# Routing steps first in the engines' orders of a four-layer decoder

## The chip, the cores and the metric

The kernel runs on one core of a Trainium2 chip. The metric is the device time of one execution in microseconds; lower is better. The core has five engines with an instruction stream each: TensorE (PE, matrix products), VectorE (DVE), ScalarE (ACT), GpSimd (POOL) and SyncE (SP, which issues DMAs). An engine runs its own instructions strictly in the order in which they were put down, and waits for another engine by a semaphore.

## The reference, cut to what matters

Four sequences of 512 tokens with 128 features go through 12 blocks, each in the form `x = layernorm(x + block(x))`: attentions of 16 heads, a linear and a quantized block, an MLP, and three blocks of experts.

```
x = ln(x + L0_attn) ; ln(x + L0_xattn) ; ln(x + L0_ffn)         # attentions, linear, quantized
x = ln(x + L1_attn) ; ln(x + L1_xattn(ctx, mask)) ; ln(x + L1_ffn)   #  8 experts, best 1
x = ln(x + L2_attn) ; ln(x + L2_xattn(ctx))       ; ln(x + L2_ffn)   # 16 experts, best 2
x = ln(x + L3_attn) ; ln(x + L3_xattn(ctx))       ; ln(x + L3_ffn)   # 31 experts, best 3, and a shared one

cross attention:  softmax(q k^T * scale, masked) v,  q: 512 tokens, k and v: 77 context rows
experts:  aff = softmax(x @ Wr + br); vals, idx = top_k(aff, K); sum over the K picks of vals * expert[idx](x)
```

The three blocks of experts need a routing: for each token its experts and gates, and for each expert the list of its tokens.

## The kernel before, in words

The program is a row of stages: a cast of the weights; **segment 1** (everything up to the first routing, all four sequences interleaved); the experts of layer 1; **segment 2** (up to the second routing); the experts of layer 2 and a group attention; **segment 3** (the last cross attention and the third routing); the experts of layer 3. The experts of a layer can start only when the tokens of all four sequences are routed. The last job of each sequence in a segment is a cross attention (named L1c in segment 1, L2x in segment 2, L3c in segment 3), and behind it its route. I call the sequences units u0 to u3, and the last stretch of a segment, in which the routes of u0 to u2 stand among the steps of later units' attention, **tail A** (segment 1, 970 to 1056 us), **tail B** (segment 2, 1660 to 1765 us) and **tail C** (segment 3, 2208 to 2320 us).

A cross attention takes its 16 heads in four groups g0 to g3. Its steps, with their lines:

- `max`: scores into the PSUM buffers psM on PE (L1536; with the mask, L1483, in L1c), and their row maxima on DVE (L1896). A sequence has 8 such steps. Step n waits on PE until DVE has taken step n-2, since there are two pairs of psM banks.
- `split` on DVE (L1912), `rows` on PE (L1642) with a copy on ACT and a DMA: the maxima become rows of the operands, and all `exp` steps of the sequence wait for them.
- `exp`: scores on PE (L1567) and the exponential on ACT (L1755), 4 heads at a time; `values` on PE (L1587); `gather` on PE (L1022, input o_raw), `share` on DVE (L1922, L1929, divides by the sums), `turn` on PE (L1022, input ot), `out` on PE (L1028, L1031).
- `post_a` on DVE (L1963, L1817, L1820: residual sum and statistics), `root` on POOL, `post_b` on DVE (L1828: the norm), `back` on PE (L1022, input xt: the transpose for the next job).

A route of one unit has these steps: `logits` on PE (L1702, L1708), `pick_a` on DVE (L2003, L2005; ahead of the first one six memsets, L1163), `soft` on ACT (L1777), `pick_b` on DVE (L1172 to L1202: the top-k), `ranks` on PE (L1209 to L1213), `slots` on DVE (L1229 to L1279), `label`, `stage` and `scatter` on POOL, `pages` on DVE (L1286 to L1317). In segment 3 the routing scratch lies in k_stack.

Steps that PE puts into PSUM take one of the two banks psA and psB (`OPENS`, L152). A bank is free again when the step that reads it has been done: for `gather` this is `share`, for `out` it is `post_a`.

**What sets the order.** The order of each engine's steps is computed before the program is built. `Plan.count` (L652) is a list scheduler: it holds for each engine the list of steps not yet placed, estimates with costs of its own when each could start, takes the engine whose next step starts first, and places it. Which step an engine takes is decided by `first_of` (L695): the earliest in its list that is ready when the engine is free, or else the one that starts soonest. **Fillers** come out of the same pass (L716 to L733): where the plan sees PE idle for about 1 us or more it puts dummy matmuls (128x512 bf16, L1597) into the PSUM bank that came free first. Nobody reads them. In the program a filler waits for that bank to be free (`since(pe, x_free[b], free)`), and then runs its whole count, whether PE would have been idle then or not:

```
if fills:
    b = min(closed, key=lambda b: bank_free[b])
    self.order["PE"].append(("fill", None, b, frees[b], fills))
```

A `max` step of a cross attention is two items in the plan's list, and the first does nothing on PE (`if not c.wide and b == 0: continue`), so that a gap in front of it is filled for both items one after the other.

Of the kernel before, what the change touches and what calls it, by code (L numbers as in the profile page):

```python
# [149 lines left out]


OPENS = ("q", "k", "v", "rq", "rk", "rows", "gather", "turn", "out", "back", "hidden", "logits", "ranks")  # L152


def pair_and_half(c, g, j):
# [29 lines left out]
class Plan:  # L185
# [347 lines left out]
    def opens(self, item):  # L533

        task, x = item[0:2]
        if task == "values":
            return item[2] == 0 and (item[3] == 0 or not x.job.att.split_values)
        return task in OPENS or (task == "local" and x.att.local)

# [115 lines left out]
    def count(self):  # L655
# [10 lines left out]
        waiting = {}  # L666
# [5 lines left out]
        free = {engine: 0.0 for engine in self.order}  # L672
# [8 lines left out]
        def ready(engine, item):  # L681

            if (engine, item) not in begin_at:
                if any(a not in ended for a in after[engine, item]):
                    return None
                begin_at[engine, item] = max([ended[a] + hop(a[0], engine) for a in after[engine, item]], default=0.0)
            at = begin_at[engine, item]
            if item[0] == "root" and self.roots.get((item[1], item[2])) != rooted:
                return None
            if engine == "PE" and self.opens(item):  # L690
                unused = [f for f in bank_free if f is not None]
                at = max(at, min(unused)) if unused else None
            return at

        def first_of(engine):  # L695

            found = None
            for i, item in enumerate(waiting[engine]):
                at = ready(engine, item)
                if at is None:  # L700
                    continue
                at = max(at, free[engine])
                if found is None or at < found[0] - 0.12:
                    found = (at, i)
                if found[0] <= free[engine]:
                    break
            return found

        while any(waiting.values()):
            found = [(first_of(engine), engine) for engine in waiting if waiting[engine]]  # L710
            assert any(f for f, _ in found), {engine: left[:2] for engine, left in waiting.items()}
            (at, i), engine = min((x for x in found if x[0]), key=lambda x: x[0][0])
            item = waiting[engine].pop(i)
# [2182 lines left out]
```

How the kernel before makes its waits and increments, by code:

```python
def since(eng, sem, n):  # L78
    if n > 0:
        eng.wait_ge(sem, n)
# [827 lines left out]
            @block.sync  # L909
# [2 lines left out]
                sp.dma_start(mask_f, io["masks"]).then_inc(loads, 16)  # L912
                sp.dma_start(mask_q_i, io["mask_q"]).then_inc(loads, 16)
                sp.dma_start(mask_k_i, io["mask_k"]).then_inc(loads, 16)
                sp.dma_start(w_q8_i, io["w_q8"]).then_inc(loads, 16)
                sp.dma_start(e_b2[:], io["e_b2"]).then_inc(loads, 16)
                sp.dma_start(ctxT[:], io["ctxT"]).then_inc(loads, 16)
                sp.dma_start(pack[:, 0:FIRST_W], io["pack"][:, 0:FIRST_W]).then_inc(loads, 16)
                for b in range(B):
                    sp.dma_start(xt[:, b], io["x"].rearrange("b (t p) d -> p b t d", p=P)[:, b]).then_inc(loads, 16)
                sp.wait_ge(cast, 3)
                for hb in range(2):
                    for k in range(K_SLOTS):
                        sp.dma_start(k_stack[64 * hb + R_BIAS:64 * hb + R_MAX, k],
                                     zeros_bf[:].unsqueeze(1).to_broadcast([3, H // 2, S])).then_inc(zeroed, 16)
                    for k in range(C_SLOTS):
                        sp.dma_start(kc_stack[64 * hb + R_BIAS:64 * hb + R_MAX, k],
                                     zeros_bf[:, 0:SC].unsqueeze(1).to_broadcast([3, H // 2, SC])).then_inc(zeroed, 16)
                sp.wait_ge(zeroed, 16 * 2 * (K_SLOTS + C_SLOTS))
                sp.wait_ge(loads, 16 * 12)
```

## Time and profile before

| | us |
|---|---|
| runs | 2477.29, 2493.87, 2493.05 (median 2493.05) |
| profiled execution | 2486.54 |
| its span, first to last instruction | 2484.6 |
| TensorE's mean granted clock | 0.892 of 2.4 GHz |

The profile is of one execution, which ran 6.5 us under the median of the three timed runs and inside their range. The three tails together are 303 us of the span, 12%; the rest is earlier blocks and the experts. In the profile a busy time of PE counts fillers like any other matmul, so PE's 85% is no measure of useful work. In a timeline, the brackets behind a row say how long the engine had been idle before it and which instruction of which engine ended the wait.

### The profile page before, as it was taken

The numbers are of one execution on the slowest core, as the hardware profiler recorded it, in microseconds if no ns is written. First come the engines' busy times: TensorE is split into PE (matmuls) and PEld (weight loads), VectorE is DVE, ScalarE is ACT, GpSimd is POOL, SyncE is SP. The second block draws the span as 40 slices with busy tenths as digits, with TensorE's granted clock in tenths as the row PEclk, the third lists the DMA queues.
The fourth block names the chain that finished last, engine by engine and source line by source line (L and its number), as shares of the span: only waits on it lengthen the run. The fifth ranks groups of instructions, "written<-read, shape, count | busy, mean of one in ns | idle before, by whom it ended". The sixth has DMA issues, their size and how long they took to land. (4 is left out here: it accounts for less than half of the span.)

```text
span 2484.6 us, 44836 instructions
## 1 busy us (share of the span) xinstructions
PE 2100.0 (85%) x15577; PEld 1056.6 (43%) x15608; DVE 1537.5 (62%) x3533; ACT 1161.9 (47%) x2248; POOL 607.7 (24%) x951
## 2 busy tenths in 40 slices
PE   4799999997799999886999999888596998788482
PEld 1133355443323334473555444443494344334362
DVE  5678766657888855546566655545366776447445
ACT  1377765572167765231465566662143443151141
POOL 4102102113421102243121111214241000215563
PEclk8799999898889999986898989888797999898696
DMA  4500111110101100071111000100492000100374
GB/s 147 191 27 27 28 40 31 29 30 1 49 16 30 41 18 17 14 250 54 37 32 34 23 22 12 34 22 27 161 342 78 1 1 1 45 17 27 87 196 146
DMA packets 135676, 148.34 MB, mean 60 GB/s; under 512 B 30033, under 2 KB 120593, under 8 KB 134174
## 3 DMA queue, kind: packets, MB, share of 16 engines
q1 hardware_dynamic: 97374, 100.77, 13.7%
q10 hardware_dynamic: 30272, 28.60, 3.6%
q0 software_dynamic: 7808, 16.10, 1.8%
q8 instruction: 127, 2.08, 0.4%
q14 instruction: 95, 0.78, 0.1%
HBM read 72.42 MB, written 26.99 MB: 40 GB/s over the span
## 5 line engine op out<-in xcount | busy, mean ns | idle before, releaser
L1896 DVE TENSOR_REDUCE maxima<-psM 128x2 f32<-128x1024 f32 (+4 forms) x640 | 678.1, 1081 | 349.0 <-PE psM L1544 131.1
L1755 ACT ACTIVATE probs<-psE 128x512 f32<-128x512 f32 (+2 forms) x1248 | 699.6, 584 | 408.1 <-PE psE L1567 190.9
L1567 PE MATMUL psE<-q_stack,k_stack 53*128 53x512 bf16 (+3 forms) x1152 | 372.1, 360 | 44.5 <-ACT probs L1755 35.1
L1544 PE MATMUL psM<-k_stack,q_stack 51*128 51x512 bf16 (+3 forms) x1280 | 353.4, 351 | 9.2 <-DVE maxima L1896 5.9
L1567 PEld LDWEIGHTS psE<-q_stack,k_stack 53*128 53x128 bf16 x1152 | 98.0, 94 | 242.1 <-ACT probs L1755 155.3
L2464 POOL DMA_INDIRECT by_token<-probs,y_slot x148 | 141.7, 958 | 130.2 <-DVE probs L2408 113.8
L1544 PEld LDWEIGHTS psM<-k_stack,q_stack 51*128 51x128 bf16 x1280 | 102.7, 98 | 165.4 <-issue 89.4
L1474 PE MATMUL psM<-masks_bf,ident_bf 64*128 64x128 bf16 (+2 forms) x832 | 156.1, 270 | 5.2 <-DMA k_stack<-k_parts 5.1
L1474 PE MATMUL psE<-masks_bf,ident_bf 64*128 64x128 bf16 (+2 forms) x960 | 156.2, 248 | 0.0
L2082 POOL TENSOR_SCALAR pool_t<-mean_var 128x4 f32<-128x4 f32 x60 | 14.9, 248 | 576.4 <-DVE mean_var L1820 572.5
L1587 PE MATMUL psB<-probs,values 128*32 128x256 f32 (+3 forms) x1728 | 154.3, 429 | 1.4 <-ACT probs L1755 0.9
L1587 PE MATMUL psA<-probs,values 128*32 128x256 f32 (+3 forms) x1600 | 149.1, 445 | 2.8 <-ACT probs L1755 1.7
L2352 ACT COPY probs<-psE 128x128 f32<-128x128 f32 x148 | 39.2, 265 | 172.3 <-PE psE L2286 169.4
L1060 POOL CAST k_parts<-work 128x512 bf16<-128x512 f32 (+2 forms) x29 | 12.5, 433 | 404.1 <-issue 238.7
L1567 PE MATMUL psE<-q_stack,kc_stack 53*77 53x512 bf16 x256 | 98.0, 437 | 13.2 <-ACT probs L1755 12.1
L1474 PEld LDWEIGHTS psE<-masks_bf,ident_bf 64*128 64x128 bf16 x960 | 93.9, 98 | 28.4 <-issue 3.8
L2286 PE MATMUL psE<-pack,probs 128*128 128x128 f32 x148 | 45.2, 306 | 71.8 <-DMA probs<-sorted 71.6
L1060 POOL CAST q_parts<-work 128x512 bf16<-128x512 f32 x36 | 22.1, 613 | 340.6 <-DVE work L1850 201.5
L1597 PE MATMUL psB<-masks_bf,ident_bf 128*128 128x512 bf16 x356 | 91.5, 412 | 15.2 <-DVE ot L1929 8.1
L1597 PE MATMUL psA<-masks_bf,ident_bf 128*128 128x512 bf16 x329 | 85.2, 412 | 12.3 <-DVE yt L1963 4.2
L1474 PEld LDWEIGHTS psM<-masks_bf,ident_bf 64*128 64x128 bf16 x832 | 81.2, 101 | 28.4 <-issue 14.9
L2404 DVE TENSOR_SCALAR y_slot<-probs,pack 128x1 int32<-128x1 int32 x148 | 31.7, 214 | 87.0 <-PE psA L2311 47.7
(508 smaller groups left out, 3736.4 us busy)
## 6 DMA issues: line engine op xcount, KB each, us to landing
q_stack<-q_parts SPq DMA_DIRECT2D x432, 64.0 KB
values<-experts_dram SPq DMA_DIRECT2D x40, 514.0 KB, 4.9
q_stack<-experts_dram SPq DMA_DIRECT2D x79, 128.5 KB, 3.2
k_stack<-k_parts SPq DMA_DIRECT2D x156, 64.0 KB
probs<-sorted ACTq DMA_DIRECT2D x148, 65.0 KB, 4.6
hid<-experts_dram SPq DMA_DIRECT2D x15, 514.0 KB, 4.8
work<-experts_dram SPq DMA_DIRECT2D x15, 514.0 KB, 4.8
sorted<-hid ACTq DMA_DIRECT2D x7, 1024.0 KB, 10.7
```

Of the source, the lines that this page charges most:

```text
L1060: me.mark(engine.tensor_copy(out[:, 0, 0:n], src[:, 0:n]))
L1474: last = nc.tensor.matmul(view, ident_bf[lo:lo + 64, side, 0:view.shape[0]], both[lo:lo + 64, side, at:at + wide].unsqueeze(1) .to_broadca ...
L1544: out, len(heads), keys, lo, max_mask(c, t), lambda i, to, start, stop: nc.tensor.matmul(to, q_stack[lo:lo + R_MAX, job.a % Q_SLOTS, pair_ ...
L1567: lambda h, to, start, stop: nc.tensor.matmul(to, ks[lo:lo + R_END, pairs[h], k * P:k * P + c.kn], q_stack[lo:lo + R_END, job.a % Q_SLOTS, ...
L1587: last = nc.tensor.matmul(x_bank[b][32 * j:32 * j + 32, q0:q1], vs[:, k, 2 * pair + hb, :], probs[:, (e.key0 + k) % 2, j, q0:q1], start=k ...
L1597: nc.tensor.matmul(x_bank[b][:, :], ident_bf[:, 0, :], masks_bf[:, 0, 0:S], start=True, stop=True)
L1755: nc.scalar.activation(probs[0:c.kn, m % 2, heads[0]:heads[-1] + 1, q0:S], psE[0:c.kn, n % 2, 0:len(heads) * (S - q0)].rearrange("p (h q) ...
L1896: nc.vector.tensor_reduce(top, psM[:, at:at + len(banks), 0:per * keys].rearrange("p b (h k) -> p b h k", h=per), AX_X, ALU.max, negate=Tr ...
L2286: nc.tensor.transpose(psE[:, i % 2, 0:P], x_in[:, i % X_SLOTS, 0:D], ident).then_inc(t_full, 1)
L2352: nc.scalar.copy(x_turned[:, i % 2], psE[:, i % 2, 0:P]).then_inc(t_taken, 1)
L2404: me.mark(nc.vector.tensor_scalar(y_slot[:, i % Y_SLOTS, :], x_in[:, i % X_SLOTS, D + 1:D + 2].bitcast(I32), col("ids", i % (B * QT), i % ...
L2464: nc.gpsimd.indirect_dma_start(by_token, bass.IndirectOffsetOnAxis(ap=y_slot[:, i % Y_SLOTS, :], axis=0), y_out[:, i % Y_SLOTS], None).the ...
```

## The change

A tuple of the routing steps' names is added (with that, all line numbers behind line 152 are one higher, and behind line 706 two), and `first_of` takes a routing step that is ready now ahead of any other step that is ready now, wherever it stands in the list.

```diff
+ROUTED = ("logits", "pick_a", "soft", "pick_b", "ranks", "slots", "label")
...
         def first_of(engine):
 
             found = None
+            routing_left = any(item[0] in ROUTED for item in waiting[engine])
             for i, item in enumerate(waiting[engine]):
                 at = ready(engine, item)
                 if at is None:
                     continue
                 at = max(at, free[engine])
-                if found is None or at < found[0] - 0.12:
+                if found is None or at < found[0] - 0.12 or (item[0] in ROUTED and at <= free[engine]):
                     found = (at, i)
-                if found[0] <= free[engine]:
+                if found[0] <= free[engine] and (item[0] in ROUTED or not routing_left):
                     break
             return found
```

Only the three tails are ordered differently. The work stays the same but for the fillers, whose number and places come out of the plan anew. SP's order is the same; POOL's `root`, `label` and `scatter` steps shift by a place or two.

TensorE in tail A, around the last `max` step of u3 (masked scores, L1483 and L1536). Before:

```order
L1213 MATMUL psA<-picked_bf,earlier_bf 128x8
L1597 MATMUL psB<-masks_bf,ident_bf 128x512 x24
L1483 MATMUL psM<-ctx_mask_q,ident_bf 128x308 x2
L1536 MATMUL psM<-kc_stack,q_stack 128x77 x8
L1597 MATMUL psB<-masks_bf,ident_bf 128x512 x6
L1642 MATMUL psB<-ident_bf,max_parts 32x128 x4
```

With the change:

```order
L1215 MATMUL psA<-picked_bf,earlier_bf 128x8
L1485 MATMUL psM<-ctx_mask_q,ident_bf 128x308 x2
L1538 MATMUL psM<-kc_stack,q_stack 128x77 x8
L1599 MATMUL psB<-masks_bf,ident_bf 128x512 x62
L1485 MATMUL psM<-ctx_mask_q,ident_bf 128x308 x2
L1538 MATMUL psM<-kc_stack,q_stack 128x77 x8
L1599 MATMUL psB<-masks_bf,ident_bf 128x512 x6
L1644 MATMUL psB<-ident_bf,max_parts 32x128 x4
```

The fillers ahead of the last `max` step of the tail were 24 and are 62; they use psB, which `post_a` of u2 frees.

VectorE in tail C, `pick_a` and `pick_b` of u1 (k_stack) against `post_a` of u2 and the shares of u3's groups g2 and g3 (recip, ot). Before:

```order
L1963 TENSOR_TENSOR yt<-psA,xt 128x512
L1817 BN_STATS stats<-yt 128x6 x4
L1820 BN_AGGR mean_var<-stats 128x2 x4
L1922 RECIPROCAL recip<-psA 128x16
L1929 TENSOR_TENSOR ot<-psA,recip 128x4x32
L2003 TENSOR_REDUCE k_stack<-psB 128x4
L2005 TENSOR_TENSOR k_stack<-psB,k_stack 128x124
L1172 TENSOR_REDUCE k_stack<-k_stack 128x4
```

With the change, the start and the end of the same piece:

```order
L2005 TENSOR_REDUCE k_stack<-psB 128x4
L2007 TENSOR_TENSOR k_stack<-psB,k_stack 128x124
L1965 TENSOR_TENSOR yt<-psA,xt 128x512
L1819 BN_STATS stats<-yt 128x6 x4
L1822 BN_AGGR mean_var<-stats 128x2 x4
L1174 TENSOR_REDUCE k_stack<-k_stack 128x4
```

```order
L1191 TENSOR_TENSOR k_stack<-pack,k_stack 128x124
L1201 TENSOR_TENSOR k_stack<-k_stack 128x124
L1204 TENSOR_TENSOR k_stack<-k_stack 128x124
L1924 RECIPROCAL recip<-psB 128x16
L1931 TENSOR_TENSOR ot<-psB,recip 128x4x32
L1924 RECIPROCAL recip<-psA 128x16
L1931 TENSOR_TENSOR ot<-psA,recip 128x4x32
```

`pick_a` of u1 stands ahead of `post_a` of u2 now, and the share of u3's g2 (which frees psB) stands behind the whole `pick_b` of u1, where it stood ahead of it.

TensorE in tail C, ahead of `ranks` of u1 (L1209 to L1213). Before:

```order
L1022 MATMUL psA<-pack,o_raw 128x128 x4
L1597 MATMUL psA<-masks_bf,ident_bf 128x512 x6
L1587 MATMUL psA<-probs,c_values 32x512 x4
L1022 MATMUL psB<-pack,o_raw 128x128 x4
L1597 MATMUL psA<-masks_bf,ident_bf 128x512 x25
L1209 MATMUL psA<-k_stack,earlier_bf 128x31 x4
```

With the change:

```order
L1024 MATMUL psB<-pack,o_raw 128x128 x4
L1589 MATMUL psA<-probs,c_values 32x512 x4
L1024 MATMUL psA<-pack,o_raw 128x128 x4
L1599 MATMUL psB<-masks_bf,ident_bf 128x512 x30
L1211 MATMUL psB<-k_stack,earlier_bf 128x31 x4
L1213 MATMUL psB<-k_stack,earlier_bf 128x124
```

The fillers ahead of `ranks` of u1 were 25 into psA and are 30 into psB, the bank that the share of u3's g2 frees.

Of the fillers of tails B and C that stand elsewhere, with their numbers before and now: in tail B 26 ahead of `max` step 3 of u3 and 44 ahead of its step 5 before; now 28 ahead of `max` step 0, which is also ahead of `values` of u2's g1, 6 ahead of step 4 and 39 ahead of step 5. In tail C now 8 that stand ahead of `values` of u2's g2 and of `ranks` of u0, where there were none; 16 ahead of a gather of u2's g2; and 42 ahead of `ranks` of u2, where there were 50.

## Rows read from the trace of the kernel before

**Rows 1.** Page, busy time of each engine: busy us, share of the span, instructions.

```profile
PE 2100.0 (85%) x15577; PEld 1056.6 (43%) x15608; DVE 1537.5 (62%) x3533; ACT 1161.9 (47%) x2248; POOL 607.7 (24%) x951
```

**Rows 2.** Windows of the three tails: start:end, length, then busy us of each engine.

```profile
core 0: us, PE busy (x) PEld busy (x) DVE busy (x) ACT busy (x) POOL busy (x), PEclk, DMA share, GB/s
970.00:1056.00 86.00, 74.74 (x475) 35.49 (x477) 49.65 (x242) 28.15 (x51) 23.59 (x43) 0.98 0.07 20
1660.00:1765.00 105.00, 81.39 (x457) 37.31 (x455) 61.11 (x277) 28.36 (x54) 41.73 (x73) 0.83 0.08 24
2208.00:2320.00 112.00, 86.64 (x452) 40.11 (x456) 80.40 (x314) 31.47 (x60) 56.27 (x96) 0.84 0.07 23
```

**Rows 3.** The same windows, fillers (line 1597) alone, both columns TensorE.

```profile
970.00:1056.00 86.00, 23.93 (x104) 10.37 (x110) 0.98 0.07 20
1660.00:1765.00 105.00, 31.66 (x124) 13.37 (x130) 0.83 0.08 24
2208.00:2320.00 112.00, 37.58 (x157) 16.22 (x162) 0.84 0.07 23
```

**Rows 4.** Timeline, VectorE, tail A: start, length, what; in brackets idle before, releaser.

```profile
977.15 0.26 DVE L1922 RECIPROCAL recip<-psA 128x16 f32<-128x16 f32 x1 [3.37 <-PE psA L1022]
...
979.11 0.69 DVE L1963 TENSOR_TENSOR yt<-psB,xt 128x512 f32<-128x512 f32 x1 [1.37 <-PE psB L1031]
...
982.47 0.17 DVE L1163 MEMSET routing<- 128x8 f32 x6 [1.35 <-PE psB L1708]
...
1003.12 1.47 DVE L1896 TENSOR_REDUCE maxima<-psM 128x8 f32<-128x616 f32 x2
1007.87 0.80 DVE L1896 TENSOR_REDUCE maxima<-psM 128x8 f32<-128x616 f32 x1 [3.27 <-PE psM L1536]
```

**Rows 5.** Timeline, TensorE, tail A.

```profile
1002.17 5.13 PE L1597 MATMUL psB<-masks_bf,ident_bf 128*128 128x512 bf16 x23 [0.72 <-DVE yt L1963]
```

**Rows 6.** Timeline, TensorE, tail B.

```profile
1673.73 1.06 PE L1587 MATMUL psB<-probs,c_values 128*32 128x512 f32 x8 [0.29 <-ACT probs L1755]
...
1692.11 6.83 PE L1597 MATMUL psA<-masks_bf,ident_bf 128*128 128x512 bf16 x25
...
1699.49 9.67 PE L1597 MATMUL psA<-masks_bf,ident_bf 128*128 128x512 bf16 x43
```

**Rows 7.** Timeline, VectorE, tail B.

```profile
1709.46 2.21 DVE L1896 TENSOR_REDUCE maxima<-psM 128x8 f32<-128x616 f32 x3 [7.55 <-PE psM L1536]
```

**Rows 8.** Timeline, VectorE, tail C, first half.

```profile
2220.10 0.26 DVE L1922 RECIPROCAL recip<-psB 128x16 f32<-128x16 f32 x1 [3.10 <-PE psB L1022]
...
2221.84 0.69 DVE L1963 TENSOR_TENSOR yt<-psA,xt 128x512 f32<-128x512 f32 x1 [1.16 <-PE psA L1031]
...
2224.71 0.28 DVE L1163 MEMSET k_stack<- 128x31 f32 x6 [0.86 <-PE psA L1708]
...
2237.28 0.34 DVE L1229 TENSOR_SCALAR k_stack<-k_stack 128x31 f32<-128x31 f32 x1 [1.41 <-PE psA L1213]
...
2248.41 0.26 DVE L1922 RECIPROCAL recip<-psB 128x16 f32<-128x16 f32 x1 [1.26 <-PE psB L1022]
...
2252.54 0.69 DVE L1963 TENSOR_TENSOR yt<-psA,xt 128x512 f32<-128x512 f32 x1 [3.54 <-PE psA L1031]
```

**Rows 9.** Timeline, VectorE, tail C, second half.

```profile
2264.58 0.18 DVE L1229 TENSOR_SCALAR k_stack<-k_stack 128x31 f32<-128x31 f32 x1 [0.82 <-PE psA L1213]
...
2290.54 0.33 DVE L1229 TENSOR_SCALAR k_stack<-k_stack 128x31 f32<-128x31 f32 x1 [3.09 <-PE psB L1213]
```

**Rows 10.** Timeline, TensorE, tail C.

```profile
2234.25 1.93 PE L1587 MATMUL psB<-probs,c_values 128*32 128x512 f32 x8 [0.60 <-ACT probs L1755]
...
2258.74 5.56 PE L1597 MATMUL psA<-masks_bf,ident_bf 128*128 128x512 bf16 x25
```

**Rows 11.** Windows inside tail C, columns as in rows 2.

```profile
2275.00:2282.00 7.00, 5.10 (x13) 1.90 (x14) 5.88 (x23) 0.31 (x1) 5.80 (x11) 0.52 0.07 21
2282.00:2290.00 8.00, 7.95 (x38) 3.63 (x37) 4.88 (x17) 0.00 (x0) 5.74 (x11) 1.00 0.10 33
```

## The prediction

> **What bounds the kernel now.** I read the page first: PE is busy 85% of the span, DVE 62% [rows 1]. That share says little here, since fillers count as busy. So I went to the windows of the three tails, the only stretches in which the order changes. They last 86, 105 and 112 us, in which DVE is busy 49.65, 61.11 and 80.40 us and PE 74.74, 81.39 and 86.64 [rows 2]; but 23.93, 31.66 and 37.58 us of PE's time are fillers [rows 3]. Without them PE would be busy about 51, 50 and 49 us. The reader is to see that no engine is full of useful work in a tail. A tail is a chain that goes from DVE to PE, ACT or POOL and back, and it is as long as DVE's work and DVE's waits. DVE's work is the same set of instructions after the change, so I read DVE's timeline in the tails and looked only at its waits and at what ended them. The largest ends all name a PE instruction: 3.27 us ahead of the last row maximum of tail A [rows 4], 7.55 us ahead of one in tail B [rows 7], 3.54 us ahead of `post_a` of u2 and 3.09 us ahead of `slots` of u2 in tail C [rows 8, 9]. Then I read what PE did in those waits: it ran fillers, 24 in 5.13 us in tail A (one record is missing) [rows 5], 25 and 43 in 6.83 and 9.67 us in tail B [rows 6], 25 in 5.56 us in tail C [rows 10]. So a filler is not free: it is queued in order ahead of the step that DVE waits for. One costs 5.13/24 = 0.214 us to 9.67/43 = 0.225 us back to back, and 6.83/25 = 0.273 us in a group that begins at the lower clock.
>
> That is the whole key to this change. The routing steps move by a few places on DVE, at no cost of work, but the plan's gaps on PE are other gaps then, and the fillers go there, waiting for a bank that may now come free late.
>
> **The change, part by part.** The sum is made against the profiled execution (2486.54 us), in DVE's waits.
>
> *Tail A.* Ahead of the last `max` step of u3 stand 62 fillers instead of 24: 62 x 0.214 = 13.3 us instead of 5.1, so +8.1. They wait for psB, which `post_a` of u2 frees, and `post_a` comes earlier now, since `pick_a` and `pick_b` of u0 move forward into a gap that DVE waits away today. The three gaps ahead of it are 3.37, 1.37 and 1.35 us [rows 4], 6.1 together; if all were filled, the gain would be 6.1, if none, 0. I take 2.0, because the two steps that can move are only about 2.7 us of work and one of the gaps (1.35) is the wait for `logits`, which the order can't shorten. Net **+6**, bounds +2 (8.1 - 6.1) and +8. The other 6 fillers, behind the last maximum, are as before.
>
> *Tail B.* The fillers ahead of steps 3 and 5 of u3 fall from 26 + 44 = 70 to 39, and 6 more stand ahead of step 4: 25 fewer at 0.225 us, -5.6. All of that is DVE waiting today (7.55 us of it at one place [rows 7]). Against that, 28 fillers (28 x 0.214 to 0.225 = 6.0 to 6.3 us) stand ahead of `max` step 0 and so of the four matmul pairs of `values` of u2's g1, which today run right away and take 1.06 us [rows 6]; the gather, the share and `out` of u2 come that much later. If DVE has routing of u0 to do meanwhile, nothing of it shows (0); if it has none, all 6.3. Since u0's `pick_b` and `slots` lie there but were moved forward, I take about the upper end. Net **+1**, bounds -6 and +6 (the first if the 28 are hidden, the last if the 25 were hidden before for the larger part).
>
> *Tail C*, wait by wait on DVE. (1) The gaps ahead of a share, `post_a` and the memsets of `pick_a`, 3.10 + 1.16 + 0.86 = 5.1 us [rows 8], take up `pick_b` work now; I keep 2.4 of them and add 0.4 for a wait for `soft`: -2.3. (2) 8 fillers (1.8 us) stand now ahead of `ranks` of u0, whose wait is 1.41 us today [rows 8]: +1.6. (3) 16 fillers, 3.5 us, stand ahead of a gather of u2's g2. DVE waits for gathers there already (1.26 us [rows 8]), so they add nearly their length: +2.8, bounds 0 and 3.5. (4) `out` of u2 comes a little sooner, 3.54 to about 2.7: -0.9. (5) The wait ahead of `slots` of u1, 0.82 us today [rows 9]. Its `ranks` stand behind 25 fillers into psA, which run beside `pick_b`, so that PE is done when DVE is. Now 30 fillers wait for psB, which the share of u3's g2 frees, and that share stands behind `pick_b`. The fillers can't begin before DVE has done all it can do without them: 30 x 0.222 = 6.7 us, or 30 x 0.273 = 8.2 us if the clock had fallen during PE's pause, with 0.8 for what lies around them, less 0.55 for the one share that follows: 6.9 to 8.4 us. Against 0.82: +6.8, taking 7.6. (6) `ranks` of u2 stand behind 42 fillers instead of 50: 3.09 us [rows 9] to 0.9, -2.2. Sum **+6** (5.8). The lower bound is -1, where (2) and (3) are hidden and the second half of (5) by the `slots` of an earlier unit; the upper +13, where all 30 run at the lower clock. That price is bounded by the same `values` group at either level: 1.06 us [rows 6] and 1.93 us [rows 10], so 0.222 x 1.93/1.06 = 0.404 us for one filler and 12.1 us for 30.
>
> Costed at nothing: the longer waits of ACT and POOL, which are busy 28.36 and 41.73 us of tail B's 105 [rows 2], and of SP, whose order is the same. POOL's labels come by a place earlier, and its stages can then run while DVE works; the experts wait for the last label alone.
>
> The sum is 6 + 1 + 6 = +13 us, 2499.5 against the profiled execution. That execution lies 6.5 us under the median of the three runs; the middle of all four is 2489.8, and on that I put the forecast: **2503 us**, +0.5%.
>
> **The clock, weighed.** PE's granted clock is 0.98 in tail A and 0.83 and 0.84 in B and C [rows 2]. In tail C it is 0.52 in a stretch where PE was busy 5.10 of 7 us and 1.00 in the next, which it filled with 7.95 of 8 us, fillers for the most part [rows 11]. So fillers at the right place hold 2.4 GHz, and a stretch in which PE pauses can let the clock fall to 1.2. The change does both: 28 and 16 new fillers early in tails B and C, and a new pause of PE ahead of the 30. In the rows alone I see no net gain, so the sum has none; the two directions are rivals 2 and 3. The Trainium skill (TensorE: Matmul & The Clock Gate, Part 1: The HAM clock gate) says that throttled is the default and activity releases the throttle, and that a 512-column matmul starts every 426.7 ns at the lower level and 215.7 ns at the higher; the rows agree with the higher (0.214 to 0.225). By the page's lower figure the 30 fillers would be 12.8 us, an estimate, and the sum +18 instead of +13.
>
> **The rivals.**
> 1. *Forecast: fillers queued behind later waits*, +13. For it: the order is fixed, and DVE waits for fillers today [rows 4 to 7]. 0.60.
> 2. *The added fillers pay in clock*, not slower. At 0.83 tail B spends (1 - 0.83)/0.5 = 34% of 105 us at the lower level, with about 0.34 x 81.39 = 28 us of PE work, which would be 14 us shorter at the higher; with a third of that on DVE's path, 4.6 us, and about the same in tail C, 9 together. With the low half of the terms (A +2, B -3, C 0) that is -10: 2480. Against it: PE's pause ahead of the 30 fillers, and A has no clock left to win. It decides if the clock of tails B and C rises above 0.92. The Trainium skill, in the section named above (TensorE: Matmul & The Clock Gate, Part 1: The HAM clock gate), speaks for it. 0.12.
> 3. *PE's new pauses let the clock fall* in tails A to C, slower. At 0.404 us a filler costs 0.19 us more than in the sum: a third of the 62 at that level, 4 more; all of the 30, 12.1 instead of 7.6, 5 more; half of tail B's 28 + 39, 6 more: 13 + 15 = +28, about 2518. It decides if the granted clock of a tail falls under 0.78. 0.13.
> 4. *No change*: the fillers are eaten by waits that the profile names otherwise (exponentials, DMAs of the rows), and routing that comes earlier gives back as much; 2490. Against it: DVE's waits are put down to PE. That the order isn't changed at all is excluded by the order itself. 0.15.
>
> **How the numbers follow.** The forecast's own bounds (-5 to +27 in the sum of ends) give with independent errors about 2494 to 2513. The range of 8 in 10 takes in rival 4 and most of rivals 2 and 3, with some 7 us by which executions of one kernel differ here: **2482 to 2518**. About 1% (25 us) is what a measurement of this kernel can tell from no change. Faster by more than that (under 2465) would need rival 2 at double its price: 0.03. Slower by more (over 2515) is half of rival 3 and the upper end of the forecast: 0.12. The same: 0.85.
>
> **What would show it.** In the profile of the changed kernel: DVE's wait ahead of the last row maximum of tail A grows from 3.27 to about 10 us with some 62 fillers on PE in it; DVE's wait ahead of `slots` of u1 in tail C grows from 0.82 to 7 or 8 us; the 7.55 us of tail B shrink to about 5, and a wait of 3 to 4 us ahead of a gather of u2 is new; the three tails last 92, 106 and 118 us. If DVE's wait in tail A is 5 us or less, the 62 fillers began early and the term is wrong; if tail C is no longer than 112, the bank's wait doesn't hold.

## The result, and the profile after

The changed kernel takes 2508.55 us (median of 6 runs, 2495.16 to 2520.56) against 2489.07 us of the kernel before (6 runs, 2477.29 to 2493.87): 0.8% slower, ratio 1.0077 with an interval of 1.0043 to 1.0111. The forecast was 2503 us, within 2482 to 2518, and no difference beyond 1%; the median lies inside that range, 5.5 us above the forecast.

The profiled execution is the slowest of the six: 2520.56 us, span 2518.8, mean clock 0.89. It lies 34 us above the profiled execution of before, so the two traces must not be subtracted as wholes. I measure each tail by two VectorE instructions instead: from the start of the first `post_a` of the segment's last cross attention (L1963, now L1965) to the start of the last `pages` product (L1313, now L1315). Windows between these marks, of the kernel before (start:end, length, busy us of each engine, granted clock, DMA):

```profile
962.88:1055.09 92.21, 81.80 (x505) 37.71 (x510) 54.81 (x255) 32.29 (x58) 27.99 (x52) 0.99 0.06 18
1656.03:1764.34 108.31, 85.36 (x471) 39.45 (x477) 62.91 (x287) 30.20 (x57) 43.36 (x76) 0.82 0.08 24
2208.99:2318.56 109.57, 85.65 (x444) 39.24 (x449) 78.58 (x310) 30.89 (x58) 56.27 (x96) 0.85 0.07 23
```

and of the changed one:

```profile
966.90:1069.81 102.91, 89.03 (x500) 39.00 (x502) 54.64 (x255) 32.57 (x58) 28.20 (x52) 0.90 0.06 17
1676.78:1785.53 108.75, 86.59 (x492) 39.49 (x499) 62.41 (x286) 30.03 (x57) 43.47 (x76) 0.88 0.08 24
2232.81:2348.25 115.44, 85.57 (x465) 39.85 (x471) 77.88 (x310) 30.04 (x58) 56.67 (x96) 0.91 0.07 22
```

Tail A is 10.7 us longer, tail B 0.4, tail C 5.9: 17.0 together, where the medians differ by 19.5. DVE's busy time is the same to 0.7 us in each; its waits grew. The other 17 us between the two profiles lie where the orders are the same: the stretch from the end of tail A to the start of tail B took 600.9 us before, 607.0 now, and 584.4 to 607.5 in the profiles below. The tails repeat better: in kernels that leave a tail as it is now, A took 101.0 to 102.9, B 108.6 to 111.1, C 115.3 to 118.8. The profile above has tail A at its longest: in the two runs on tail C below, which leave tail A alone, it takes 101.0 us, 8.8 more than before. The kernel before has 92.2 in every profile that keeps its tail A, three in all.

Tail A, the answers to [rows 4, 5]; DVE's last row maximum, then PE's fillers ahead of it:

```profile
1019.02 0.80 DVE L1898 TENSOR_REDUCE maxima<-psM 128x8 f32<-128x616 f32 x1 [6.98 <-PE psM L1538]
```

```profile
1005.13 13.33 PE L1599 MATMUL psB<-masks_bf,ident_bf 128*128 128x512 bf16 x60 [0.16 <-issue]
```

The 62 fillers (two records missing) take 13.33 us where 24 took 5.13, and DVE waits 6.98 us where it waited 3.27. The wait grew by less than the fillers because DVE itself comes later: `slots` of u1 now stands ahead of the two maxima that come before the last one.

Tail B, answers to [rows 6, 7]; PE's two large groups of fillers, and DVE's two waits:

```profile
1694.88 7.68 PE L1599 MATMUL psA<-masks_bf,ident_bf 128*128 128x512 bf16 x27 [0.71 <-DMA q_stack<-q_parts]
...
1725.23 7.71 PE L1599 MATMUL psA<-masks_bf,ident_bf 128*128 128x512 bf16 x34 [0.22 <-issue]
```

```profile
1705.98 0.26 DVE L1924 RECIPROCAL recip<-psA 128x16 f32<-128x16 f32 x1 [3.62 <-PE psA L1024]
...
1733.24 2.21 DVE L1898 TENSOR_REDUCE maxima<-psM 128x8 f32<-128x616 f32 x3 [5.94 <-PE psM L1538]
```

The 7.55 us ahead of the maxima became 5.94, and the new wait ahead of a share is 3.62: one place gave what the other took.

Tail C, answers to [rows 8, 9], DVE:

```profile
2243.27 0.28 DVE L1165 MEMSET k_stack<- 128x31 f32 x6 [2.46 <-PE psA L1710]
...
2258.41 0.18 DVE L1231 TENSOR_SCALAR k_stack<-k_stack 128x31 f32<-128x31 f32 x1 [5.26 <-PE psB L1215]
...
2273.43 0.26 DVE L1924 RECIPROCAL recip<-psA 128x16 f32<-128x16 f32 x1 [2.55 <-PE psA L1024]
2275.26 0.26 DVE L1924 RECIPROCAL recip<-psB 128x16 f32<-128x16 f32 x1 [1.25 <-PE psB L1024]
2277.94 0.29 DVE L2005 TENSOR_REDUCE k_stack<-psB 128x4 f32<-128x124 f32 x1 [2.09 <-PE psB L1710]
2279.34 0.69 DVE L1965 TENSOR_TENSOR yt<-psA,xt 128x512 f32<-128x512 f32 x1 [0.80 <-PE psA L1033]
...
2297.55 0.18 DVE L1231 TENSOR_SCALAR k_stack<-k_stack 128x31 f32<-128x31 f32 x1 [7.87 <-PE psB L1215]
...
2320.79 0.18 DVE L1231 TENSOR_SCALAR k_stack<-k_stack 128x31 f32<-128x31 f32 x1 [0.32 <-PE psA L1215]
```

and PE ahead of the two long ones, answers to [rows 10]:

```profile
2252.91 3.19 PE L1599 MATMUL psA<-masks_bf,ident_bf 128*128 128x512 bf16 x7 [2.58 <-DVE ot L1931]
...
2289.46 7.81 PE L1599 MATMUL psB<-masks_bf,ident_bf 128*128 128x512 bf16 x29 [6.80 <-DVE ot L1931]
```

Here the mechanism can be read off two rows. PE has nothing to do for 6.80 us, until a share (`ot`) on DVE frees psB; that share stands behind `pick_b` of u1. Only then do the 30 fillers begin, and for 7.81 us DVE has nothing to do, since its next step needs the `ranks` behind them. Two engines that could have worked side by side take turns.

### The profile page after: what moved, and what is told of

The parts are those of the page before. It is cut to its first block and busy times, and to the rows that moved or that the text cites. A ratio compares the mean times of both kernels' runs of the same rounds, so it can differ in the third digit from the quotient of the medians.

```text
span 2518.8 us, 44910 instructions
## 1 busy us (share of the span) xinstructions
PE 2118.3 (84%) x15614; PEld 1063.2 (42%) x15645; DVE 1535.4 (61%) x3533; ACT 1162.9 (46%) x2248; POOL 608.6 (24%) x951
## 5 line engine op out<-in xcount | busy, mean ns | idle before, releaser
L1599 PE MATMUL psA<-masks_bf,ident_bf 128*128 128x512 bf16 x433 | 116.6, 427 | 18.6 <-DVE yt L1965 6.3
L1599 PE MATMUL psB<-masks_bf,ident_bf 128*128 128x512 bf16 x289 | 74.2, 410 | 19.0 <-DVE ot L1931 15.4
## 6 DMA issues: line engine op xcount, KB each, us to landing
sorted<-hid ACTq DMA_DIRECT2D x7, 1024.0 KB, 10.7
```

The costliest lines, as they stand in the source:

```text
L1599: nc.tensor.matmul(x_bank[b][:, :], ident_bf[:, 0, :], masks_bf[:, 0, 0:S], start=True, stop=True)
```

## The experiments

Theory F: a filler costs its length when it stands ahead of a step that DVE waits for, above all when it begins late because its bank is freed late. Rival O: the order of the real steps costs. Rivals C and K: what counts is the clock that fillers hold. Each kernel is built from one of the two by editing the list that the planner has put down. "Tails" are the lengths between the marks above, from one profile each.

**All fillers out of the tails, from either order** (22 groups, 402 matmuls, in the kernel before; the first expectation gives too low a count).

```diff
+    first = next(i for i, item in enumerate(self.order["PE"]) if item[0] == "logits")
+    self.order["PE"] = [item for i, item in enumerate(self.order["PE"])
+                        if i < first or item[0] != "fill"]
```

From the kernel before:

> The order of before, without the fillers behind the first logits of each segment (12 groups and 302 matmuls fewer... the rest of the program as it was). Theory F (a filler that stands ahead of a step that DVE waits for costs its own length, a tail's clock is worth less): tail A, from post_a of u0 to the last pages step, 92.2 us before, becomes 87 to 90; tail B, 108.3, becomes 98 to 104; tail C, 109.6, becomes 104 to 107; the whole 10 to 20 us faster than before. Rival C (the fillers hold the clock and earn more than they cost): the granted clock of the tails falls from 0.98, 0.83 and 0.84 to 0.6 to 0.7, each tail gets 5 to 15 us longer, and the whole is 15 to 40 us slower than before.

From the changed kernel:

> The changed order, without the fillers behind the first logits of each segment. Theory F: the whole difference between the two kernels is where the fillers stand, so that this lies within 4 us of the same removal from the kernel before, in the whole and in each tail; DVE's wait ahead of slots of u1 in tail C, 7.87 us in the changed kernel, is under 1.5. Rival O (the order itself costs: u3's share of g2 and g3 stands behind pick_b of u1, post_a behind slots): 10 to 20 us slower than the same removal from the kernel before.

Ratios to before 0.9978 (0.9951 to 1.0006) and 0.9979 (0.9948 to 1.0009). The windows, order of before first, then the changed one:

```profile
957.20:1059.70 102.50, 77.02 (x401) 33.94 (x400) 54.69 (x256) 32.48 (x58) 27.92 (x52) 0.69 0.06 16
1644.20:1747.60 103.40, 63.75 (x347) 31.33 (x346) 62.74 (x287) 30.48 (x57) 43.41 (x76) 0.60 0.08 25
2190.50:2296.50 106.00, 54.65 (x287) 28.57 (x286) 79.27 (x310) 30.83 (x58) 56.30 (x96) 0.65 0.07 24
```

```profile
962.70:1063.40 100.70, 72.41 (x402) 31.51 (x400) 54.34 (x255) 32.53 (x58) 28.14 (x52) 0.74 0.06 17
1669.50:1769.70 100.20, 57.47 (x348) 28.60 (x347) 62.89 (x286) 30.05 (x57) 43.35 (x76) 0.69 0.08 25
2215.60:2322.40 106.80, 51.77 (x287) 26.50 (x287) 78.13 (x309) 30.20 (x58) 56.53 (x96) 0.67 0.07 24
```

Without fillers the two orders cost the same as far as can be told: the medians are 2483.0 and 2488.9 us, each ratio has some 7 us to either side, and the tails add up to 311.9 and 307.7 us. The 10 to 20 us of rival O did not come: what the change costs hangs on the fillers. But the tails don't agree with one theory. B and C are 4 to 9 us shorter than with fillers in the same order although the clock is down to 0.60 to 0.69 there: theory F. Tail A of the old order is 10 us longer, 102.5 against 92.2, with the clock at 0.69 against 0.99: there rival C is right, which I had not expected. Tail A of the changed order is as long without fillers (100.7) as with them (101.0 to 102.9).

**The 38 fillers of tail C that wait for a share.**

```diff
-L1599 MATMUL psA<-masks_bf,ident_bf 128x512 x8
 L1589 MATMUL psA<-probs,c_values 32x512 x4
 L1211 MATMUL psB<-k_stack,earlier_bf 128x31 x4
...
-L1599 MATMUL psB<-masks_bf,ident_bf 128x512 x30
 L1211 MATMUL psB<-k_stack,earlier_bf 128x31 x4
```

> The changed kernel without the 8 fillers ahead of ranks of u0 and without the 30 ahead of ranks of u1 in tail C. Theory F: DVE's waits ahead of slots of u0 and u1, 5.26 and 7.87 us, become 2 to 3 and 0.5 to 1.5 us; tail C, 115.4 us, becomes 104 to 108; the whole is 8 to 11 us faster than the changed kernel. Rival O: the waits stay at 4 us or more, ended by a gather or a share, and tail C stays above 112. Rival C: the clock falls in what follows and gives 5 us back.

Tail C 106.4 us, ratio 1.0013 (0.998 to 1.0046). DVE's waits ahead of `slots` of u0 and u1:

```profile
2238.48 0.18 DVE L1231 TENSOR_SCALAR k_stack<-k_stack 128x31 f32<-128x31 f32 x1 [1.91 <-PE psB L1215]
...
2272.13 0.18 DVE L1231 TENSOR_SCALAR k_stack<-k_stack 128x31 f32<-128x31 f32 x1
```

5.26 became 1.91, and 7.87 is gone. The 9.0 us of tail C are back, in the range of theory F.

**The fillers kept, the share moved.** On DVE the share of u3's g2 goes ahead of `pick_b` of u1.

```diff
+L1924 RECIPROCAL recip<-psB 128x16
+L1931 TENSOR_TENSOR ot<-psB,recip 128x4x32
 L1174 TENSOR_REDUCE k_stack<-k_stack 128x4
...
 L1204 TENSOR_TENSOR k_stack<-k_stack 128x124
-L1924 RECIPROCAL recip<-psB 128x16
-L1931 TENSOR_TENSOR ot<-psB,recip 128x4x32
```

> The changed kernel with one step moved: in tail C the share of u3's g2 stands ahead of pick_b of u1 on VectorE, all 30 fillers ahead of ranks of u1 kept. Theory F with the bank: the fillers begin when the share frees psB and run beside pick_b, so DVE's wait ahead of slots of u1 falls from 7.87 us to 0.5 to 1.5, with 0 to 2 us of a new wait for the gather; tail C from 115.4 to 107.5 to 110; the whole 5 to 8 us faster than the changed kernel. Rival (the 30 fillers cost their length wherever they begin): the wait stays at 6 us or more.

Tail C 110.1 us, ratio 1.0047 (1.0017 to 1.0076). DVE at `slots` of u1, and PE's 30 fillers:

```profile
2274.14 0.18 DVE L1231 TENSOR_SCALAR k_stack<-k_stack 128x31 f32<-128x31 f32 x1
```

```profile
2267.43 6.42 PE L1599 MATMUL psB<-masks_bf,ident_bf 128*128 128x512 bf16 x29
```

The same 30 fillers now run beside `pick_b` and end at 2273.85, 0.3 us before DVE takes up `slots`; nobody waits. The tail ends 0.1 us above the range of theory F. So in tail C it is not the filler that costs but its beginning: the bank that the plan took for free is freed by a step behind the work which the filler should have covered.

**Tail A: 24 fillers ahead of the last maximum instead of 62, and 124.**

```diff
 L1538 MATMUL psM<-kc_stack,q_stack 128x77 x8
-L1599 MATMUL psB<-masks_bf,ident_bf 128x512 x62
+L1599 MATMUL psB<-masks_bf,ident_bf 128x512 x24
 L1485 MATMUL psM<-ctx_mask_q,ident_bf 128x308 x2
```

> The changed kernel with 24 fillers ahead of the last max step of tail A, as before, instead of 62; nothing else differs. Theory F: tail A, 102.9 us in the changed kernel, becomes 94 to 97 (38 x 0.22 = 8.4 us less, of which some may go to a wait for VectorE), DVE's wait ahead of the last maximum falls from 6.98 to under 1, and the whole is 5 to 10 us faster than the changed kernel, 9 to 15 slower than before. Rival C: the 62 held the clock; with 24 tail A's granted clock falls under 0.90 and its length stays at 100 us or more.

> The changed kernel with 124 fillers ahead of the last max step of tail A instead of 62. Theory F: 62 x 0.22 = 13.6 us more, split at 65 to 67 us, tail A 113 to 117 us, the whole 11 to 15 us slower than the changed kernel (ratio to before 1.012 to 1.014). Rival (they run in time that is free anyway or hold the clock): under 6 us more.

With 24, tail A takes 100.9 us, ratio 1.0052 (1.0028 to 1.0077); with 124, 117.6 us, ratio 1.0125 (1.0088 to 1.0163). DVE's last maximum with 124 and with 24:

```profile
1037.89 0.80 DVE L1898 TENSOR_REDUCE maxima<-psM 128x8 f32<-128x616 f32 x1 [20.36 <-PE psM L1538]
```

```profile
1015.72 0.80 DVE L1898 TENSOR_REDUCE maxima<-psM 128x8 f32<-128x616 f32 x1 [4.04 <-PE psM L1538]
```

Upwards a filler costs its length: 62 more, 14.7 us more. Downwards not: 38 fewer bring the split of u3 from 53.2 us behind the start of the tail (51.7 in the two runs on tail C) to 48.7, but the tail's end only 2.0 us forward, and against those two runs 0.1. Among u3's exponentials the clock is 0.50 for 12 us, where it was 1.00 in the kernel before. Windows, with 24 fillers and then of the kernel before:

```profile
1022.00:1034.00 12.00, 12.00 (x37) 3.39 (x36) 5.65 (x35) 5.32 (x9) 2.48 (x4) 0.50 0.02 6
```

```profile
1017.00:1029.00 12.00, 12.00 (x70) 4.65 (x69) 7.30 (x41) 8.17 (x15) 3.29 (x6) 1.00 0.05 17
```

PE issues 37 matmuls in 12 us instead of 70. From the start of u3's first exponential to the end of its last `values`, in the kernel before, in the changed one and in the one with 24 fillers:

```profile
1013.95:1032.34 18.39, 18.17 (x98) 6.83 (x96) 11.06 (x60) 11.87 (x21) 8.12 (x10) 1.00 0.07 23
```

```profile
1024.20:1044.45 20.25, 19.44 (x84) 5.83 (x84) 8.62 (x49) 11.48 (x20) 4.14 (x5) 0.83 0.05 14
```

```profile
1020.90:1045.31 24.41, 23.67 (x84) 6.60 (x84) 8.56 (x49) 11.46 (x20) 4.13 (x5) 0.66 0.04 11
```

These stretches begin 51.1, 57.3 and 52.8 us into the tail. With 62 fillers the larger part of the loss is the late start; with 24 it is this stretch, 6.0 us longer at a clock of 0.66. By its marks rival C had this run right: a granted clock of 0.88 over the tail, and a length of 100.9 us. Theory F had not: DVE still waits 4.04 us where it had forecast under 1, and the tail is not down to 94 to 97. The whole, 1.0052 against 1.0077 with overlapping intervals, settles nothing more.

**The clock behind the rows of u3.** The plan has 3 fillers there now, 17 before.

```diff
 L1644 MATMUL psB<-ident_bf,max_parts 32x128 x4
-L1599 MATMUL psA<-masks_bf,ident_bf 128x512 x3
+L1599 MATMUL psA<-masks_bf,ident_bf 128x512 x17
 L1024 MATMUL psA<-pack,xt 128x128 x4
```

> The kernel with 24 fillers ahead of the last max step of tail A, and besides 17 instead of 3 behind the rows of u3, where PE waits for the rows' DMA. Theory K (in tail A most of the loss is the clock: with 3 fillers PE pauses for the DMA, the clock falls to 0.5 for about 8 us, and the exponential steps and values run at the lower level): the granted clock of tail A rises from 0.87 to 0.95 or more, and tail A from 100.9 to 95 to 98 us (3 us of fillers given, 6 to 8 us of clock won). Theory F alone (a filler costs its length): 14 more fillers ahead of the back step of u2 and of the exponentials, tail A 102 to 104 us.

(With the 24 as well.) Tail A 99.9 us, ratio 1.0064 (1.0034 to 1.0095): from u3's first exponential to its last `values` the clock is 0.91 instead of 0.66, and `post_a` of u3 comes 2.7 us sooner (79.4 us into the tail instead of 82.1), but behind it the clock is 0.76 instead of 0.89 and the last route takes 1.6 us longer. Theory K gets a part, not the 3 to 6 us it claimed; the 102 to 104 us of theory F did not come either. The same stretch as above, in this run:

```profile
1025.47:1044.74 19.27, 18.14 (x86) 5.65 (x85) 8.70 (x49) 11.27 (x20) 4.13 (x5) 0.91 0.04 14
```

**`slots` of u1 behind the split of u3 on DVE, as before**; alone, and with the 24 and the 17 (each timed in one execution alone: 2509.91 and 2512.75 us).

```diff
+L1898 TENSOR_REDUCE maxima<-psM 128x2x4 x3
+L1912 CAST max_parts<-maxima 128x8x8
+L1914 TENSOR_TENSOR max_parts<-maxima,max_parts 128x8x8
...
-L1898 TENSOR_REDUCE maxima<-psM 128x2x4 x3
-L1912 CAST max_parts<-maxima 128x8x8
-L1914 TENSOR_TENSOR max_parts<-maxima,max_parts 128x8x8
```

> The changed kernel with one step moved in tail A: slots of u1 stands behind the split of u3 on VectorE, as before; the 62 fillers stay. Theory F: the 62 begin when post_a of u2 has read psB and end 13.5 us later whatever DVE does meanwhile, so that the split of u3 stays 51 to 53.5 us behind post_a of u0 (46.0 before, 53.2 in the changed kernel) and tail A at 100 to 104 us. Rival O (the order on DVE, slots ahead of two maxima, is what delays the split): the split at 46 to 48.5, tail A at 95 to 98.

> The changed kernel with all three suspects of tail A put back: 24 fillers ahead of the last max step, slots of u1 behind the split, 17 fillers behind the rows of u3. If these are all there is, the split comes at 45.5 to 46.5 us and tail A takes 92 to 95 us, with a granted clock of 0.95 or more up to post_a of u3. If something else of the new order costs (back and logits of u2 ahead of the first exponential), tail A stays at 96 or more with the split at 46.

Alone: split at 51.6 us, as theory F said, yet tail A 113.2 us. With all three: split at 43.5, 2.5 us ahead of the kernel before, yet tail A 103.1. Neither theory had this. PE ahead of the first exponential, `slots` moved alone:

```profile
1018.38 1.12 PE L1024 MATMUL psA<-pack,xt 128*128 128x128 f32 x4 [4.06 <-DVEq L1998]
1020.18 0.20 PE L1704 MATMUL psB<-rows,ones 3*128 3x32 bf16 x1 [0.68 <-ACT xT L1808]
1020.31 1.88 PE L1710 MATMUL psB<-pack,xT 128*128 128x8 f32 x8
1022.04 0.63 PE L1485 MATMUL psE<-ctx_mask_k,ident_bf 128*77 128x512 bf16 x1
```

In the changed order `back` and `logits` of u2 (the first three rows) stand ahead of u3's first exponential on PE; before, they stood behind the third and the fifth. `back` waits 4.06 us for `post_b` of u2, which waits on DVE behind `slots`. PE idles, and the exponentials and `values` behind it run at the lower level: `values` 1.94 us instead of 1.06. With all three put back, the first exponential starts 51.7 us into the tail, 0.6 us later than in the kernel before. What is lost behind it is clock; the same stretch as above:

```profile
1022.31:1048.32 26.01, 25.27 (x86) 7.02 (x85) 8.69 (x49) 11.35 (x20) 6.72 (x9) 0.61 0.06 18
```

It takes 7.6 us more than the 18.39 us at 1.00 in the kernel before. So tail A has a second cost in the new order, which taking fillers out does not remove. That it comes from PE's pauses around `back` and `logits` is read off these rows and was not tested.

**Versions meant to be faster.** The order of before without the fillers behind the first `logits` of segments 2 and 3; the same, and without the 24 ahead of the last maximum of tail A; and segment 1 of before with the changed order in segments 2 and 3, no fillers in tail B, and the 38 of tail C left out.

```diff
+    if self.routing.n != 8:        # segments 2 and 3
+        first = next(i for i, item in enumerate(self.order["PE"]) if item[0] == "logits")
+        self.order["PE"] = [item for i, item in enumerate(self.order["PE"])
+                            if i < first or item[0] != "fill"]
```

> The order of before; no fillers behind the first logits of segments 2 and 3, those of segment 1 kept. From the tails seen so far: A 92.2, B 103.4, C 106.0, together 301.6 against 310.1: 8 us faster than before, ratio 0.9966. Against the mixed version 3 us slower if the changed order is worth something in tail B once its fillers are gone, the same if not.

> The order of before, no fillers behind the first logits in segments 2 and 3, and in tail A only the 24 ahead of the last max step taken out. Theory F: the split comes 3.0 to 3.5 us earlier (42.5 to 43.5), and the 6 and 17 fillers behind it keep the clock, so tail A takes 89 to 90 us instead of 92.2; with 102.5 and 105.8 for B and C the tails are 298, 12 us less than before, ratio 0.994. Rival C: the clock falls in the pause of some 2 us on PE and tail A takes 95 us or more, ratio 0.997 to 1.000.

> A version meant to beat both: segment 1 in the order of before with its fillers; segments 2 and 3 in the changed order, tail B without fillers behind its first logits, tail C without the 8 and the 30. From the tails seen so far: A 92.2, B 100.2, C 106.4, together 298.8 against 310.1 before: 11 us faster than before, ratio 0.9955. If the clock at the entry of the experts matters (tail B ends cold), 3 to 8 us of that are given back there.

Ratios 0.995 (0.9928 to 0.9973), 0.9939 (0.9912 to 0.9965) and 0.9976 (0.9944 to 1.0008); tails together 300.6, 297.8 and 299.6 us against 310.1. The second has the lowest ratio, 2475.84 us against 2490.6; the third can't be told from the kernel before. The windows of the second:

```profile
974.20:1066.10 91.90, 80.24 (x488) 36.11 (x486) 54.74 (x255) 32.28 (x58) 27.93 (x52) 0.95 0.06 19
1657.40:1757.60 100.20, 60.00 (x348) 30.40 (x347) 62.85 (x286) 30.28 (x57) 43.44 (x76) 0.64 0.08 26
2203.30:2309.00 105.70, 53.72 (x288) 26.84 (x287) 78.45 (x309) 30.89 (x58) 56.35 (x96) 0.67 0.07 24
```

The gain is that of tails B and C. Taking the 24 out of tail A brought the split 3.1 us forward (42.9 instead of 46.0) and the end 0.3: the 17 fillers behind the rows ran at the lower level in part (5.86 us instead of 3.84 for 16), and the exponentials started where they had started. Whether the changed order is worth anything once fillers are gone can't be told: the intervals overlap, and the tails differ by 1.0 us.

## Why the prediction was right, point by point

*What bounds a tail*: shown for tail C, where each of two edits takes a long wait of DVE away and the tail gets shorter by 5 to 9 us. In all three DVE's work is the same and its waits make the difference. In tails A and B a part of what DVE waits for is PE's real work at a lower or a higher clock, which the sum had at nothing.

*Tail A, +6 forecast, +10.7 measured* (+8.8 in the two runs on tail C), beyond the upper bound of +8. Up to the split of u3 the term held: 53.2 us instead of 46.0, +7.2 (+5.6 in those two). Fillers +8.2 (13.33 against 5.13), as forecast; they begin 1.1 us earlier in the tail, since `post_a` of u2 comes sooner, where I took 2.0. The other 3.5 us are behind the split, and no term had them: +0.9 to `post_a` of u3 and +2.6 in the last route. There the clock is lower (0.90 over the tail, 0.99 before): rival 3's mechanism in the one tail where I had written that there was no clock to win, and did not write that there was one to lose. The mark that I had set, a wait of about 10 us, came out at 6.98, because DVE spends 4.5 us of it in `slots` of u1. And the 62 fillers are not shown to be the cause of the loss: with 24 in their place the tail is as long (100.9), with `slots` and the 17 put back too it is 103.1. Either way some 9 us are lost, with the 62 by a late start of the exponentials, without them by the clock. So there is luck in the number of tail A, and which step of the new order lets the clock fall stays open.

*Tail B, +1 forecast, +0.4 measured*: both marks came, a new wait of 3.62 us (3 to 4 forecast) and the old one of 7.55 at 5.94 (5 forecast). But the terms of the sum were -5.6 and +6.3, and these two places show -1.6 and +3.6. Two things that no term had took part as well. From the split of u3 to its `post_a` the changed kernel is 4.9 us faster, at a granted clock of 0.81 instead of 0.65 (windows of before, then of the changed kernel):

```profile
1711.93:1744.48 32.55, 25.93 (x111) 10.25 (x112) 13.26 (x65) 12.97 (x24) 9.78 (x14) 0.65 0.06 18
```

```profile
1735.71:1763.40 27.69, 21.32 (x110) 8.52 (x111) 13.27 (x64) 12.89 (x24) 9.80 (x14) 0.81 0.07 21
```

Behind that it is 2.3 us slower: 31 fillers stand ahead of `back` of u3 now, where there were 23, and DVE's wait for the `logits` of u3 grew from 2.68 us to 4.94:

```profile
1752.87 0.23 DVE L2003 TENSOR_REDUCE routing<-psB 128x4 f32<-128x64 f32 x1 [2.68 <-PE psB L1708]
```

```profile
1774.07 0.23 DVE L2005 TENSOR_REDUCE routing<-psB 128x4 f32<-128x64 f32 x1 [4.94 <-PE psB L1710]
```

That the net came out at +0.4 is in part luck. (The prices of 0.225 and 0.273 us divide by 43 and 25 records where 44 and 26 fillers stand; 0.220 and 0.263 change nothing in the sum.)

*Tail C, +6 forecast, +5.9 measured.* By DVE's waits: (1) 5.1 to 2.46 and 0.53 for `soft`, -2.1 (-2.3 forecast). (2) `ranks` of u0 1.41 to 5.26, +3.9 (+1.6 forecast): mis-sized, and by the very mechanism that I had priced at (5). The 8 fillers wait 2.58 us for a share, which stands behind `pick_b` of u0, and then run at the lower level, 3.19 us for 7. (3) The place was wrong: the 16 fillers run beside `slots` of u0, and the share of u2's g2 behind them shows no wait.

```profile
2260.50 3.63 PE L1599 MATMUL psB<-masks_bf,ident_bf 128*128 128x512 bf16 x15
```

```profile
2265.95 0.22 DVE L1924 RECIPROCAL recip<-psB 128x16 f32<-128x16 f32 x1
```

The 1.26 us that the term was read from is the wait ahead of the share of u3's g1. That one is 1.25 now, and the one ahead of it, of u3's g0, 2.55, where the kernel before had

```profile
2246.57 0.26 DVE L1922 RECIPROCAL recip<-psA 128x16 f32<-128x16 f32 x1 [0.54 <-PE psA L1022]
```

so +2.0 (+2.8 forecast), near the number by luck. (4) 3.54 to 2.09 + 0.80, -0.7 (-0.9 forecast). (5) 0.82 to 7.87, +7.1 (+6.8 forecast): the largest term, and the runs without the fillers and with the share moved take it back, each alone. (6) 3.09 to 0.32, -2.8 (-2.2 forecast). These sum to +7.4; what takes them down to 5.9 is 0.7 us less of DVE's work and small waits, the largest of 0.53 us.

*The clock, and rival 2.* In tails B and C the granted clock rose with the added fillers, 0.82 to 0.88 and 0.85 to 0.91, as the rows of tail C had suggested. This is in line with the Trainium skill (TensorE: Matmul & The Clock Gate, Part 1: The HAM clock gate): activity releases the throttle. Over a whole tail it brought nothing: the same tails are shorter at 0.60 to 0.69 without fillers. Rival 2 had its turning point at 0.92, which the clock came near to. A gain of its kind is seen in one stretch, the 4.9 us of tail B, and other places of that tail took it back. How much of it is owed to the fillers isn't shown: without any, the stretch takes 31.0 us in the old order and 28.4 in the new. Rival 3 holds in tail A alone, and there in part: its sign, a tail's clock under 0.78, did not come. Rival 4 falls: 15 to 17 us lie in the tails.

The forecast sum was +13, the tails show +17.0 (15 with tail A as in the two runs on tail C), the medians +19.5 with an interval of about 11 to 28.

Not tried: the back and logits of u2 put behind the exponentials again, with the 62 kept; this would tell how much of what tail A loses behind the split is theirs.

## What to carry to other kernels

A dummy instruction that keeps an engine's clock up stands in that engine's queue like any other: ask what frees its operands and who waits behind it, and after each change of the order look again at where the planner has put it. A group that begins when a late step frees its bank makes two engines take turns; moving that one step, or the fillers, gave 5 to 9 us back in a tail of 115. Whether the clock is worth its fillers is a question for each stretch: in tails B and C, where VectorE's chain sets the pace, it was not; in tail A of the old order, where TensorE is busy for 12.00 of 12 us among the exponentials, it was worth 10 us, and in the new order nothing.

## What the runs showed of the hardware

A stretch of the same instructions in the same order took 584.4 to 607.5 us from one profile to the next (the end of tail A to the start of tail B), so that profiles of single executions differ by 20 us and more; lengths between two marks close by repeat within 3.5 us and often within 0.3. With 124 fillers in a row one takes 26.94/124 = 0.217 us. With no fillers the granted clock of a tail falls to 0.60 to 0.74, and the whole program is no slower for it (0.9978, 0.9951 to 1.0006).
